# Slot numbers of the weight copies, read for seven groups at a time

### What is the reference?

```python
def reference(x, itok_B_0_63, L0_cond_W, L0_cond_b):
    ...
        selected_W = W[cat_ids]
        selected_b = b[cat_ids]
        out = jnp.einsum('bsd,bdh->bsh', x, selected_W) + selected_b[:, None, :]
        return out
    x = x + _L0_cond_ref(x, itok_B_0_63, L0_cond_W, L0_cond_b)
    return x
```

### What was edited?

Each engine reads its slot numbers at groups 2 and 9 only, for seven groups at once, with one read for each of its copies in a group (VectorE makes two). For that, `copy_row` is laid out so that the numbers of one copy lie next to each other over the groups, and the two VectorE instructions that write it write in that order. The order of waits and copies in each queue stays as it was.

```diff
@@ -23,6 +23,7 @@
     LANDED = GROUPS // 2
     OUT_BANKS = 6
     IN_FLIGHT = 16
+    READ_AT_ONCE = 7
     EARLY_STORES = (39, 51)
     DIRECT = 2 * G
     OWN = DIRECT // G
@@ -72,7 +73,7 @@
         own_slot = sb("own_slot", [33, B], f32)
         to_unread = sb("to_unread", [33, B], f32)
         aside = sb("aside", [33, B], f32)
-        copy_row = sb("copy_row", [33, 2, B // 2, 2], i32)
+        copy_row = sb("copy_row", [33, 2, 2, GROUPS, 2], i32)
         category = sb("category", [C, 1], f32)
         off_diagonal = sb("off_diagonal", [P, P], f32)
         ident = sb("ident", [P, P], f32)
@@ -165,22 +166,31 @@
         def matrix(n):
             return w_sb[:, n * MATRIX:(n + 1) * MATRIX]
 
+        def by_engine(row):
+            return row[32:33, :].rearrange("o (g i half) -> o half i g", half=2, i=2)
+
+        slots_read = [{}, {}, {}]
+
         def place_weights(eng, copy, mine, g):
 
             if g == OWN:
                 eng.wait_ge(slots_made, 2)
                 eng.wait_ge(nothing_made, 1)
             by_half, at = COPIERS[mine]
-            slots = values(eng, copy_row[32:33, by_half, 2 * g + at[0]:2 * g + at[-1] + 1].rearrange("o i k -> o (i k)"),
-                           (UNREAD + 2 * UNREADS - 1) * MATRIX)
+            if (g - OWN) % READ_AT_ONCE == 0:
+                last = min(g + READ_AT_ONCE, GROUPS)
+                for i in at:
+                    slots_read[mine][i] = values(eng, copy_row[32:33, by_half, i, g:last].rearrange("o g k -> o (g k)"),
+                                                 (UNREAD + 2 * UNREADS - 1) * MATRIX)
             for earlier in range(0 if g == OWN else g - 1, g):
                 eng.wait_ge(w_loaded[earlier], 16 * G)
             for i in range(len(at)):
+                source, target = slots_read[mine][at[i]][2 * ((g - OWN) % READ_AT_ONCE):][:2]
                 copied = len(at) * (g - OWN) + i
                 reused = UNREADS * len(at) // 2
                 if copied >= reused:
                     eng.wait_ge(w_copied[mine], copied - reused + 1)
-                copy(slot(slots[2 * i + 1]), slot(slots[2 * i])).then_inc(w_copied[mine], 1)
+                copy(slot(target), slot(source)).then_inc(w_copied[mine], 1)
 
         @block.sync
         def _(sp):
@@ -312,10 +322,9 @@
             dve.wait_ge(slots_step, 2)
             nc.vector.tensor_scalar(first_exponent[32:33, :], served[32:33, :].bitcast(i32), 23, None,
                                     ALU.logical_shift_right).then_inc(slots_step, 1)
-            nc.vector.tensor_tensor(copy_row[32:33, :, :, 1], aside[32:33, :].rearrange("o (i half) -> o half i", half=2),
-                                    own_slot[32:33, :].rearrange("o (i half) -> o half i", half=2), ALU.add).then_inc(slots_made, 1)
+            nc.vector.tensor_tensor(copy_row[32:33, :, :, :, 1], by_engine(aside), by_engine(own_slot), ALU.add).then_inc(slots_made, 1)
             dve.wait_ge(slots_step, 3)
-            nc.vector.tensor_scalar(copy_row[32:33, :, :, 0], first_exponent[32:33, :].rearrange("o (i half) -> o half i", half=2),
+            nc.vector.tensor_scalar(copy_row[32:33, :, :, :, 0], by_engine(first_exponent),
                                     -float(MATRIX // 2), float(TOP * MATRIX // 2), ALU.mult, ALU.add).then_inc(slots_made, 1)
 
             dve.wait_ge(row_made, 1)
```

### Where does the old version spend its time?

One profiled execution on the slowest core, in us unless ns is written; L12 is line 12 of the kernel. 1 busy time (PEld: TensorE's weight loads), 2 busy tenths in 40 slices (PEclk: granted clock), 3 DMA queues, 4 the chain that ended last, 5 costly groups with the idle time before them and its releaser, 6 DMA issues.

```text
span 54.1 us, 1828 instructions
## 1 busy us (share of the span) xinstructions
PE 46.8 (86%) x624; PEld 31.3 (58%) x624; DVE 33.0 (61%) x84; ACT 17.6 (33%) x23; POOL 12.8 (24%) x28
## 2 busy tenths in 40 slices
PE   2999995999999399959999999699999999999300
PEld 1665963675458177646467676467668966665000
DVE  3940988885875076727654767399785549637300
ACT  0090070009700843019401930293465045600000
POOL 5900000003500063005401630190633046000000
PEclk9999999999999999999999999999999999999998
DMA  0599999999999999999999999999999999999860
GB/s 0 114 374 383 349 377 390 382 385 399 391 396 367 394 374 386 386 396 376 385 388 386 386 386 405 411 388 399 389 411 405 388 415 383 403 406 388 318 226 15
DMA packets 10556, 19.33 MB, mean 358 GB/s; under 512 B 1010, under 2 KB 1330, under 8 KB 10546
## 3 DMA queue, kind: packets, MB, share of 16 engines
q1 hardware_dynamic: 10034, 18.35, 91.4%
q10 hardware_dynamic: 512, 0.85, 4.9%
HBM read 21.04 MB, written 4.19 MB: 467 GB/s over the span
## 4 chain that ended last, share of the span: by engine, by line
DMA 31%; SPq 29%; PE 19%; issue 10%; DVE 3%; DVEq 0%
DMA w_sb<-in_L_cond_W 29%; SPq L193 23%; PE out_ps L408 17%; SPq L147 4%; SPq L158 2%; DMA ids_row<-in_itok_B 2%; PE xt_ps L376 2%; DVE x_sb L348 1%; DVE w_sb L183 1%; DVE x_sb L352 1%; PE out_ps L396 1%; DVEq L183 0%; DVEq L182 0%
## 5 line engine op out<-in xcount | busy, mean ns | idle before, releaser
L408 PE MATMUL out_ps<-w_sb,xt_sb 128*32 128x256 f32 x512 | 29.8, 380 | 2.6 <-DMA w_sb<-in_L_cond_W 2.5
L408 PEld LDWEIGHTS out_ps<-w_sb,xt_sb 128*32 128x32 f32 x512 | 18.5, 109 | 11.7 <-issue 3.1
L183 POOL COPY w_sb<-w_sb x14 | 10.7, 769 | 32.5 <-DMA w_sb<-in_L_cond_W 32.0
L183 DVE COPY w_sb<-w_sb x28 | 14.0, 545 | 6.0 <-DMA w_sb<-in_L_cond_W 5.8
L348 DVE TENSOR_TENSOR x_sb<-out_ps,x_sb 128x512 f32<-128x512 f32 x15 | 10.3, 689 | 7.7 <-PE out_ps L408 7.2
L232 ACT ACTIVATE w_sb<-w_sb x14 | 8.8, 629 | 14.9 <-DMA w_sb<-in_L_cond_W 14.6
L232 ACT ACTIVATE xt_sb<-xt_ps 128x1024 f32<-128x1024 f32 x8 | 8.1, 1018 | 11.9 <-PE xt_ps L376 11.9
L376 PEld LDWEIGHTS xt_ps<-ident,x_sb 128*128 128x128 f32 x64 | 8.5, 209 | 3.0 <-issue 2.9
L376 PE MATMUL xt_ps<-ident,x_sb 128*128 128x128 f32 x64 | 10.1, 302 | 0.0
L419 PE MATMUL out_ps<-idle 128*128 128x256 bf16 x23 | 4.7, 374 | 1.1 <-DVE idle L273 1.1
L419 PEld LDWEIGHTS out_ps<-idle 128*128 128x128 bf16 x23 | 2.7, 128 | 2.2 <-DVE idle L273 1.1
(11 more groups left out here) (49 smaller groups left out, 10.8 us busy)
## 6 DMA issues: line engine op xcount, KB each, us to landing
w_sb<-in_L_cond_W SPq DMA_DIRECT2D x64, 256.0 KB, 5.4
x_sb<-in_x SPq DMA_DIRECT2D x6, 512.0 KB, 7.8
out<-x_sb SPq DMA_DIRECT2D x6, 512.0 KB, 7.7
x_sb<-in_x ACTq DMA_DIRECT2D x3, 256.0 KB, 3.9
out<-x_sb SPq DMA_DIRECT2D x3, 256.0 KB, 3.7
x_sb<-in_x SPq DMA_DIRECT2D x1, 256.0 KB, 3.2
out<-x_sb SPq DMA_DIRECT2D x2, 128.0 KB, 2.6
table<-in_L_cond_b ACTq DMA_DIRECT2D x1, 64.0 KB, 4.3
```

Source lines behind the costliest of these rows:

```text
L183: copy(slot(slots[2 * i + 1]), slot(slots[2 * i])).then_inc(w_copied[mine], 1)
L408: made = nc.tensor.matmul(rows_ps(g, j)[b * M:(b + 1) * M], xt_sb[:, g // 2 % XT_RING, g % 2, j, e, b * M:(b + 1) * M], matrix(g * G + b)[ ...
```

### How long did it take before?

| what | before |
|---|---|
| median of three runs | 55.96 us (55.7 to 56.17) |
| profiled execution, its own time | 55.84 us |
| profiled execution, span | 54.1 us |
| TensorE matmul busy | 46.8 us (86%) |
| VectorE busy | 33.0 us (61%) |
| ScalarE busy | 17.6 us (33%) |
| GpSimd busy | 12.8 us (24%) |
| weight loads' and stores' main queue, share of 16 DMA engines | 91.4% |

### Did it help?

The edit cost 12.9% of the run time.

| what | before | after |
|---|---|---|
| median of six runs each | 55.90 us (55.70 to 56.17) | 63.19 us (62.97 to 63.37) |
| ratio, with its 95% interval | 1 | 1.1295 (1.1266 to 1.1323) |
| profiled execution, its own time | 55.84 us | 62.97 us |
| profiled execution, span | 54.1 us | 60.8 us |
| VectorE busy | 33.0 us | 29.6 us |

The kernel became 13% slower, with the same products, copies and additions.

A forecast was written before the change was run, and what follows sets the result against it. Weight transfers, not the copies, were taken to decide TensorE's progress. A gain of 0 to 0.2 us and delays taken up by waits summed to -0.2 to +0.2 us, likeliest 0: 55.9 us, range 55.4 to 56.5 us.

The forecast's parts named there:

- 1.2 us as forecast: Group 9: VectorE's copies would start at about 33.4 instead of 32.17 us, still ready for TensorE at 34.86 us.
- A read of fourteen takes about 0.9 us: VectorE's merged reads: about 0.9 us each, estimated from reads of four (0.344 us) and SyncE's mostly of sixteen (0.98 us).
- 4.8 us of reads on VectorE's queue become 3.6 us: VectorE's queue: 14 x 0.344 = 4.8 us become 4 x 0.9 = 3.6 us, 1.2 us saved.
- Group 2 is late by 0.9 us and a later wait for a transfer takes that up: Group 2: copies and TensorE start 0.9 us later than 13.51 us; TensorE's 0.90 us idle before 18.81 us absorbs it.
- From 34.86 us on TensorE has no slack, and if the long reads take clearly more than 1.8 us, the time ends at 56.7 us: Group 9: copies and addition run past 34.86 us, adding 0.7 us; chance of slower by over 1% 0.20.
- a rival only: Strongest way to the other side: long reads at group 9 add 0.7 us; chance of slower by over 1% 0.20.
- the sum: Whole kernel: gains and delays together between -0.2 and +0.2 us, with 0 likeliest.
- The reads saved are hardly on the path: VectorE's queue: reads run while the engine computes or waits, so the 1.2 us saved gain only 0 to 0.2 us.

### Why was the prediction wrong?

The main cause: what it costs to read numbers into registers depends on the byte at which the read begins. Each copy has a row of its own in `copy_row`, with 8 bytes for each group. A read of fourteen numbers that began at byte 16 of the row (group 2) took 1.33 and 1.56 us on VectorE; one that began at byte 72 (group 9), 8 bytes past a multiple of 16, took 3.17 and 4.14 us. VectorE makes two of the latter one behind the other, so its copies of group 9 come 7.3 us late instead of 1.2 us as forecast, and TensorE waits 5.75 us for them and then runs its next 64 products at a lower clock, 2.5 us slower. When all numbers were moved on by 8 bytes, the slow reads went from group 9 to group 2 (3.20 and 3.43 us there, 1.32 and 1.38 us at group 9). When VectorE alone read eight groups at a time, so that all its reads began on a multiple of 16 bytes and the second pair came at group 10, the kernel took 56.06 us instead of 63.19 us, though the reads of ScalarE and GpSimd at group 9 still took 3.5 and 3.8 us.

What fits most of the lengths is four numbers at a step from a multiple of 16 bytes, and one number at a step otherwise or for what is left over. On VectorE four took 0.34 us, twelve 0.85 us, sixteen 1.11 and 1.34 us; two took 0.54 us, and fourteen from the wrong start 3.17 / 14 = 0.23 to 4.14 / 14 = 0.30 us a number. The steps themselves are in no trace; they are worked out from these lengths. Every read here had an even count, so a longer step for two numbers would fit as well; and every slow one began 8 bytes past a multiple of 16, so 4 or 12 bytes past it are open.

The Trainium skill, in "DMA: Bandwidth & Descriptors", section "Latency and other measured facts", puts a floor of about 600 ns under `tensor_load`. The reads of four numbers here lie below it, at 0.34 us on VectorE; for this kernel the measurement decides. The Trainium skill, in "SBUF — State Buffer", section "Specifications (TRN2)", says that SBUF has lines of 16 bytes and that each crossing to a new line is penalised. Counting lines would not tell these reads apart: counted from the start of the row, bytes 16 to 72 and bytes 72 to 128 both touch four, yet took 1.3 to 1.6 and 3.2 to 4.1 us.

Point by point:

- "A read of fourteen takes about 0.9 us": this is the step that failed. A read took 1.33 and 1.56 us from the right start and 3.17 and 4.14 us from the wrong one. The 0.9 us was scaled from SyncE's reads of sixteen (0.98 us), which begin on a multiple of 16 bytes, and from VectorE's of four, which do too. ScalarE's and GpSimd's reads in the kernel before showed that the length alone does not set the time: 0.49 and 0.52 us for two numbers, more than VectorE's 0.34 us for four.

```profile
L147 POOLq TENSOR_LOAD <-copy_row x14: 504/516/1097, 7.5 to 44.0; - x14
L147 ACTq TENSOR_LOAD <-copy_row x14: 489/493/1118, 12.4 to 45.2; - x14
```

- "4.8 us of reads on VectorE's queue become 3.6 us": they became 10.2 us. The 4.8 us were fourteen times the median; added up read by read they were 6.2 us.
- "Group 2 is late by 0.9 us and a later wait for a transfer takes that up": the read that stood there before took 0.58 us, not the 0.874 us of a later group, and the delay was 2.3 us, but it was taken up; by the products at 29.92 us TensorE was 0.35 us late. When all engines read eight groups at a time, with aligned reads still in two bunches, the kernel took 56.32 us, 0.6% over before.
- "From 34.86 us on TensorE has no slack, and if the long reads take clearly more than 1.8 us, the time ends at 56.7 us": the mechanism is what happened, and the two reads took 7.3 us, four times the 1.8 us. It was carried as a rival only, and priced at 0.7 us. A good start would not have avoided all of it: in the run with the numbers moved on by 8 bytes, the two fast reads at group 9 took 2.7 us, and TensorE idled 1.14 us behind them.
- Not in the sum at all was TensorE's clock. It was granted at 1.00 of full speed until TensorE fell idle, 0.89 on average from 33.5 to 40.4 us, most of which it idled, and 0.58 over the 6.3 us behind it, and 64 products took 6.19 instead of 3.66 us: 2.5 us of the loss.
- "The reads saved are hardly on the path": right. With the new layout and 28 short reads on VectorE, 18.0 us of them instead of 6.2 us, the kernel took 55.87 us, the same as before.

### What carries over to other kernels?

Before reads into registers are merged, look up in a trace what one read costs by its length and by where it begins, and lay the rows out so that each begins on a multiple of 16 bytes and holds a multiple of four numbers. Work in an engine's queue that is spread between its instructions can be free although it adds up to 18 us; work in one lump, in front of copies that a busy engine waits for, can cost most of its length (7.3 us of reads made TensorE wait 5.75 us). And a wait of several us in front of TensorE should be priced with the slower clock behind it (2.5 us here).

### What was not expected of the hardware?

- A read of two numbers (0.54 us on VectorE) took longer than a read of four (0.34 us), and one of fourteen (1.33 and 1.56 us) longer than one of sixteen (1.11 and 1.34 us) from the same start.
- TensorE's idle times at group 2, of 1.91 us with eight groups at a time on VectorE alone and of 2.35 us with seven, left its granted clock at 1.00. Those of 5.75 us (at group 9 with seven groups at a time) and 6.12 us (at group 2 with the numbers 8 bytes on) were followed by 0.58 over 6.3 us and 0.56 over 3.6 us.
- With eight groups at a time, the reads of ScalarE, GpSimd and SyncE began together at 31.7 to 31.8 us and took 1.46, 1.54 and 1.57 us, though the first two had only twelve numbers to fetch; at group 2, with sixteen numbers and 4.5 us apart, ScalarE's took 1.21 and GpSimd's 1.25 us, and SyncE's reads took 0.98 us in the median. Whether they hold each other up was not tried. With seven groups at a time, the longest read, VectorE's second one at group 9 (4.14 us), had no other read beside it.
- Some reads around 37 us were longer whatever the layout: VectorE's read of four at 36.9 us in the kernel before took 0.87 instead of 0.34 us, and one of its reads of two at 36.7 us, with the new layout read group by group, 1.27 instead of 0.54 us. The 4.14 us read (35.1 to 39.3 us) and ScalarE's 1.93 us (35.8 to 37.7 us) lie over the same time. What holds them up is open; the 0.5 to 0.7 us that it costs are too little for the 2 us between slow and fast reads.
